# Gate scores, row places and the two normalisations of a graph attention and expert kernel, regrouped over the engines

## What was changed

Four things change in the batch loop, and the pipeline is one batch deeper at its front.

- The gate's bias is no longer added by VectorE into a tile `gate`. It is split once into three bf16 parts, and TensorE adds them in PSUM with one more matmul for each 128 rows; VectorE's `max` and `max_index` read the scores in PSUM.
- ScalarE makes both exponentials of a row's two scores in one activation and sums them by `accum_out`, in place of VectorE's `1 + egap`.
- Ranks and running base are added in one instruction into `posn`, whose last 8 columns are the next base.
- GpSimd computes the reciprocal roots of both normalisations in one chain of four instructions on 4 columns, at the end of its body; before there were two chains on 2 columns. The split of queries and keys and the addition of `bo` now come ahead of it. The statistics of the first normalisation are taken one batch earlier, and the load of `x` is one batch earlier too and stands behind the packing DMAs in SyncE's list.

```diff
-            pipeline(eng, body, -4, 4, (NB - 8) // 2, 2, NB + 3, chains)
+            pipeline(eng, body, -5, 4, (NB - 10) // 2, 2, NB + 3, chains)
...
-                if has(b, 4, NB):
-
-                    _, q = use(i, par, 4)
-                    ge_apart(sp, s_xn, b + 3)
-                    ge(sp, s_xb, b + 3)
-                    sp.dma_start(chunks(xin[:, q, :]), batch_of(x_v, b + 4)).then_inc(s_xin[q], DMA)
-                if isinstance(b, int) and b == -4:
-                    small_weights()
...
+                if has(b, 5, NB):
+
+                    _, q = use(i, par, 5)
+                    ge_apart(sp, s_xn, b + 4)
+                    ge(sp, s_xb, b + 4)
+                    sp.dma_start(chunks(xin[:, q, :]), batch_of(x_v, b + 5)).then_inc(s_xin[q], DMA)
+                if isinstance(b, int) and b == -5:
+                    small_weights()
...
-                if has(b, 3, NB):
-
-                    h, q = use(i, par, 3)
-                    ge_apart(pool, s_ln, b + 4)
-                    link(g.tensor_scalar(var_e[:, :], mv[:, q, :, 1], LN_EPS, None, ALU.add))
-                    link(g.tensor_tensor(rstd[:, q, :], var_e[:, :], neg_half[:, :], ALU.pow))
-                    link(g.tensor_tensor(shift[:, q, :], mv[:, q, :, 0], rstd[:, q, :], ALU.mult))
-                    g.tensor_tensor(shift[:, q, :], shift[:, q, :], minus1[:, :], ALU.mult).then_inc(s_rstd, 1)
-                    if isinstance(b, int) and b == -3:
-                        pool.wait_ge(s_w, DMA * 7)
-                    pool.wait_ge(s_xin[q], DMA * (h + 1))
-                    g.tensor_tensor(chunks(x1[:, tile_span((b + 3) * NC, NC)]), chunks(xin[:, q, :]),
-                                    bo_bc[:, :].unsqueeze(1).broadcast_to([P, NC, D]), ALU.add).then_inc(s_xb, 1)
...
                     link(g.tensor_tensor(part_of(q, 1), halves(qk), part_of(q, 0), ALU.subtract))
                     g.tensor_tensor(part_of(q, 2), halves(rest), part_of(q, 1),
                                     ALU.subtract).then_inc(s_parts, 1)
-                if has(b, -1, NB):
-
-                    ge_apart(pool, s_ln2, b)
-                    ge_apart(pool, s_x2, b - 1)
-                    link(g.tensor_scalar(var2[:, :], mv2[:, :, 1], LN_EPS, None, ALU.add))
-                    link(g.tensor_tensor(rstd2[:, :], var2[:, :], neg_half[:, :], ALU.pow))
-                    link(g.tensor_tensor(shift2[:, :], mv2[:, :, 0], rstd2[:, :], ALU.mult))
-                    g.tensor_tensor(shift2[:, :], shift2[:, :], minus1[:, :], ALU.mult).then_inc(s_rstd2, 1)
-
-            batches(pool, body, [(link, 2 * 9)])
+                if has(b, 3, NB):
+
+                    h, q = use(i, par, 3)
+                    if isinstance(b, int) and b == -3:
+                        pool.wait_ge(s_w, DMA * 7)
+                    pool.wait_ge(s_xin[q], DMA * (h + 1))
+                    g.tensor_tensor(chunks(x1[:, tile_span((b + 3) * NC, NC)]), chunks(xin[:, q, :]),
+                                    bo_bc[:, :].unsqueeze(1).broadcast_to([P, NC, D]), ALU.add).then_inc(s_xb, 1)
+                if has(b, 4, NB) or has(b, -1, NB):
+
+                    lo, hi = 0 if has(b, 4, NB) else NC, 2 * NC if has(b, -1, NB) else NC
+                    if has(b, 4, NB):
+                        ge_apart(pool, s_ln, b + 5)
+                        ge_apart(pool, s_xn, b + 4)
+                    if has(b, -1, NB):
+                        ge_apart(pool, s_ln2, b)
+                        ge_apart(pool, s_x2, b - 1)
+                    link(g.tensor_scalar(rstd[:, lo:hi], mv[:, lo:hi, 1], LN_EPS, None, ALU.add))
+                    link(g.tensor_tensor(rstd[:, lo:hi], rstd[:, lo:hi], neg_half[:, lo:hi], ALU.pow))
+                    link(g.tensor_tensor(shift[:, lo:hi], mv[:, lo:hi, 0], rstd[:, lo:hi], ALU.mult))
+                    g.tensor_tensor(shift[:, lo:hi], shift[:, lo:hi], minus1[:, lo:hi], ALU.mult).then_inc(s_rstd, 1)
+
+            batches(pool, body, [(link, 2 * 6)])
...
-                        ge_apart(act, s_rstd2, b - 1)
+                        ge_apart(act, s_rstd, b + 4)
                         for c in range(NC):
                             ins = s.activation(rows[:, q, c, 0, 0:D], x1[:, tile_span((b - 2) * NC + c, 1)],
-                                               ACT.Identity, bias=shift2[:, c:c + 1], scale=rstd2[:, c:c + 1])
+                                               ACT.Identity, bias=shift[:, NC + c:NC + c + 1],
+                                               scale=rstd[:, NC + c:NC + c + 1])
...
                         act.wait_ge(s_top, b - 1)
                         for c in range(NC):
-                            ins = s.activation(egap[:, c:c + 1], top[:, c, 0:1], ACT.Exp,
-                                               bias=top[:, c, 1:2], scale=-1.0)
+                            ins = s.activation(egap[:, c, :], top[:, c, 0:SLOTS], ACT.Exp, bias=top[:, c, 1:2],
+                                               scale=-1.0, accum_out=den2[:, c:c + 1])
...
+            def gate_bias():
+
+                link.count(v.memset(bg_rows[:, :], 0.0))
+                link(v.tensor_copy(bg_part[:, 0, :], bg_bc[:, :]))
+                link(v.tensor_tensor(bg_rest[:, 0, :], bg_bc[:, :], bg_part[:, 0, :], ALU.subtract))
+                link(v.tensor_copy(bg_part[:, 1, :], bg_rest[:, 0, :]))
+                link(v.tensor_tensor(bg_rest[:, 1, :], bg_rest[:, 0, :], bg_part[:, 1, :], ALU.subtract))
+                link(v.tensor_copy(bg_part[:, 2, :], bg_rest[:, 1, :]))
+                for k in range(3):
+                    v.tensor_copy(bg_rows[32 * k:32 * k + 1, :], bg_part[32 * k:32 * k + 1, k, :]).then_inc(s_bg, 1)
...
                     if m == 4 and last:
-                        ge_apart(dve, s_gin, b - 1)
-                        for c in range(NC):
-                            link.count(v.max(top[:, c, :], gate[:, c, :]))
+                        ge_apart(dve, s_gate, b - 1)
+                        for c in range(NC):
+                            link.count(v.max(top[:, c, :], psX[:, c * E:(c + 1) * E]))
...
                     if m == 7 and last:
-
-                        link.after()
-                        v.tensor_tensor(base[:, :], psR[:, NC * E:(NC + 1) * E], base[:, :], ALU.add).then_inc(s_rin, 1)
-                        dve.wait_ge(s_gexp, b - 1)
-                        link.count(v.tensor_scalar(den2[:, :], egap[:, :], 1.0, None, ALU.add))
-
+                        ge_apart(dve, s_rank, b - 1)
+                        ge(dve, s_rin, b - 2)
+                        v.tensor_tensor(posn[:, q2, :, :],
+                                        psR[:, 0:(NC + 1) * E].rearrange("p (c e) -> p c e", c=NC + 1),
+                                        posn[:, 1 - q2, NC, :].unsqueeze(1).broadcast_to([P, NC + 1, E]),
+                                        ALU.add).then_inc(s_rin, 1)
...
-                    if m == 1 and front:
-                        ge_apart(dve, s_ln, b + 3)
-                        ge_apart(dve, s_xin[q3], DMA * (h3 + 1))
-                        for c in range(NC):
-                            link.count(v.bn_stats(stats[:, c, :], xin[:, q3, c * D:(c + 1) * D]))
-                    if m == 3 and last:
-                        dve.wait_ge(s_gate, b - 1)
-                        v.tensor_tensor(gate[:, :, :], psX[:, 0:NC * E].rearrange("p (c e) -> p c e", c=NC),
-                                        bg_bc[:, :].unsqueeze(1).broadcast_to([P, NC, E]), ALU.add).then_inc(s_gin, 1)
+                    if m == 3 and front:
+                        ge_apart(dve, s_ln, b + 4)
+                        ge_apart(dve, s_xin[q4], DMA * (h4 + 1))
+                        for c in range(NC):
+                            link.count(v.bn_stats(stats[:, c, :], xin[:, q4, c * D:(c + 1) * D]))
...
-                    if m == 3 and front:
+                    if m == 5 and front:
                         link.after_apart()
-                        for c in range(NC):
-                            ins = v.bn_aggr(mv[:, q3, c, :], stats[:, c, :])
+                        ge_apart(dve, s_rstd, b + 4)
+                        for c in range(NC):
+                            ins = v.bn_aggr(mv[:, c, :], stats[:, c, :])
...
-                            link.count(v.max_index(topi[:, c, :], top[:, c, :], gate[:, c, :]))
+                            ins = v.max_index(topi[:, c, :], top[:, c, :], psX[:, c * E:(c + 1) * E])
+                            if c < NC - 1:
+                                link.count(ins)
+                        ins.then_inc(s_gin, 1)
...
-                    if m == 6 and last:
-                        dve.wait_ge(s_rank, b - 1)
-                        ge(dve, s_rin, b - 2)
-                        link.count(v.tensor_tensor(posn[:, :, :], psR[:, 0:NC * E].rearrange("p (c e) -> p c e", c=NC),
-                                                   base[:, :].unsqueeze(1).broadcast_to([P, NC, E]), ALU.add))
```

(64 more changed lines are left out.)

## The program it belongs to

```python
x = x + gnn(layernorm(x), adj, Wq, Wk, Wv, Wo, bo)
x = x + ffn(layernorm(x), Wg, bg, W1, b1, W2, b2)

# gnn: scores = q @ k.T / sqrt(16) + log(adj + 1e-6); softmax; @ v; @ Wo.T + bo

# ffn:
gate_scores = einsum('bsd,ed->bse', x, Wg) + bg
topk_scores, topk_idx = top_k(gate_scores, 2)
topk_probs = softmax(topk_scores)
combine = sum(topk_probs[..., None] * one_hot(topk_idx, 8), axis=-2)
for e in range(8):
    h = relu(x @ W1[e].T + b1[e])
    out = out + combine[..., e:e + 1] * (h @ W2[e].T + b2[e])
```

## Where the time went without the edit

| | before |
|---|---|
| median of 3 runs, us | 783.54 |
| lowest and highest, us | 780.43 and 783.68 |
| the profiled execution, us | 781.89 |
| its span, us | 780.2 |
| TensorE matmul busy | 678.1 us (87%) |
| VectorE busy | 590.9 us (76%) |
| ScalarE busy | 554.4 us (71%) |
| GpSimd busy | 569.9 us (73%) |

### Profiler output for the unedited kernel

How to read it: one execution, slowest core, us unless ns; L and a number is a source line. 1 busy time by engine, 2 the same in 40 slices (tenths; PEclk the granted TensorE clock), 3 DMA queues, 4 the chain that set the end, 5 groups by cost and what they waited for, 6 DMA issues and landing times.

```text
span 780.2 us, 28677 instructions
## 1 busy us (share of the span) xinstructions
PE 678.1 (87%) x7057; PEld 587.0 (75%) x7058; DVE 590.9 (76%) x1916; ACT 554.4 (71%) x1507; POOL 569.9 (73%) x707
## 2 busy tenths in 40 slices
PE   3589889898998989898898983799999999999993
PEld 1467777776776777677676752799999999999993
DVE  1479999999999999999999984365666566565552
ACT  3468788787878878788887761577777677677761
POOL 5645878788787878878787645376877878778685
PEclk9999999999999999999999995799999999999997
DMA  2867756464655646455564822254545545445453
GB/s 57 205 166 180 195 142 163 121 168 124 152 143 139 164 121 165 122 152 147 136 167 116 218 83 72 45 67 59 73 62 68 64 64 68 63 66 68 61 69 31
DMA packets 105667, 88.66 MB, mean 114 GB/s; under 512 B 12440, under 2 KB 90912, under 8 KB 105632
## 3 DMA queue, kind: packets, MB, share of 16 engines
q1 hardware_dynamic: 80960, 68.95, 34.2%
q0 software_dynamic: 24096, 19.03, 18.6%
q10 hardware_dynamic: 576, 0.27, 0.1%
HBM read 51.87 MB, written 36.32 MB: 113 GB/s over the span
## 4 chain that ended last, share of the span: by engine, by line
PE 32%; DMA 17%; issue 16%; POOL 15%; DVE 12%; SPq 3%; DVEq 2%; POOLq 1%; ACT 1%; ACTq 0%
DMA out<-yw,xr 7%; POOL routed_rows L543 6%; PE psS L1074 6%; PE psT L1074 5%; DMA kp<-qk_parts 5%; PE psR L1086 5%; PE psQ L1086 5%; DMA qk_parts<-parts 3%; DVE pT L781 3%; SPq L440 2%; PE psS L930 2%; PE psO L954 2%; POOL parts L566 1%; PE psT L939 1%; DMA xr<-routed_rows 1%
## 5 line engine op out<-in xcount | busy, mean ns | idle before, releaser
L592 POOL DMA_INDIRECT out<-yw,xr x136 | 211.6, 1556 | 77.8 <-DVE yw L904 39.5
L612 ACT ACTIVATE ex<-psS,nmax 128x256 f32<-128x256 f32 x512 | 215.4, 476 | 64.3 <-DVE nmax L743 59.2
L743 DVE TENSOR_REDUCE nmax<-psS 128x2 f32<-128x512 f32 x256 | 172.8, 675 | 35.8 <-PE psS L930 34.7
L543 POOL DMA_INDIRECT routed_rows<-rows,posi x128 | 127.1, 993 | 66.8 <-DVE posi L791 35.0
L781 DVE SCALAR_TENSOR_TENSOR pT<-adj_in,psT 128x512 f32<-128x512 f32 x256 | 170.7, 667 | 0.4 <-PE psT L939 0.4
L892 DVE TENSOR_SCALAR hT<-psT,b1T 128x128 f32<-128x128 f32 x272 | 82.8, 346 | 98.2 <-PE psT L1074 96.1
L939 PE MATMUL psT<-ident,ex 128*128 128x128 f32 x1024 | 155.3, 274 | 0.0
L939 PEld LDWEIGHTS psT<-ident,ex 128*128 128x128 f32 x1024 | 121.0, 141 | 4.0 <-issue 0.2
L930 PE MATMUL psS<-kp,qp 96*128 96x256 bf16 x512 | 99.7, 277 | 22.9 <-DMA kp<-qk_parts 22.0
L954 PE MATMUL psO<-pT,vaug 128*32 128x128 f32 x2048 | 83.0, 280 | 26.8 <-DVE pT L781 26.7
L694 ACT ACTIVATE hT<-psS,b1T 128x128 f32<-128x128 f32 x272 | 83.8, 359 | 13.7 <-issue 11.4
(11 more groups left out here) (134 smaller groups left out, 1102.1 us busy)
## 6 DMA issues: line engine op xcount, KB each, us to landing
qk_parts<-parts SPq DMA_DIRECT2D x32, 384.0 KB, 2.7
xr<-routed_rows SPq DMA_DIRECT2D x136, 65.0 KB
adj_in<-in_adj_t SPq DMA_DIRECT2D x32, 256.0 KB, 3.4
qp<-qk_parts SPq DMA_DIRECT2D x32, 192.0 KB
kp<-qk_parts SPq DMA_DIRECT2D x32, 192.0 KB
xin<-in_x SPq DMA_DIRECT2D x32, 128.0 KB, 3.2
qp<-qk_parts SPq DMA_DIRECT2D x32, 128.0 KB
kp<-qk_parts SPq DMA_DIRECT2D x32, 128.0 KB
```

Source lines behind the costliest of these rows:

```text
L543: g.indirect_dma_start(xs, bass.IndirectOffsetOnAxis(ap=posi[:, q, k:k + 1], axis=0), rows[:, q, c, s, :], None).then_inc(s_sc[q], DMA)
L592: g.indirect_dma_start(out, bass.IndirectOffsetOnAxis(ap=xr[:, v, D:D + 1].bitcast(U32), axis=0), yw[:, v, :], None, compute_op=ALU.add).t ...
L612: ins = s.activation(ex[:, m % 2, j * N:(j + 1) * N], psS[:, m % 2, j * N:(j + 1) * N], ACT.Exp, bias=nmax[:, m % 4, j:j + 1])
L743: v.tensor_reduce(nmax[:, (m + 2) % 4, :], psS[:, m % 2, :].rearrange("p (j k) -> p j k", j=2), AX.X, ALU.max, negate=True).then_inc(s_max, 1)
```

## Measured

The kernel now needs 2.0% more time.

| | before | after |
|---|---|---|
| median of 4 runs, us | 783.33 | 798.95 |
| lowest and highest, us | 780.43 and 783.68 | 794.09 and 802.40 |
| ratio of the times, 95% interval | | 1.0202 (1.0156 to 1.0248) |
| the profiled execution, us | 781.89 | 794.09 |
| its span, us | 780.2 | 792.4 |

The account below looks back on a forecast made before the run. The prediction took VectorE to bound the batch loop, at about 13.6 us a batch, until TensorE binds at about 12.2. It summed 26 + 5 - 2 - 9 to 20 us less: 763 us, likely within 752 to 776.

Parts of the forecast that it names:

- what the prediction had in its sum: Batch loop: 26 us off VectorE plus 5 us idle time, minus 2 and 9 us, making 20 us less.
- the bias addition: VectorE, batch loop: an instruction of 167 ns a batch leaves, counted in full as saved.
- one addition of ranks and base: VectorE, batch loop: one of the two additions leaves, 142 ns a batch counted as saved.
- the sum behind the exponentials: VectorE, batch loop: an instruction of 513 ns a batch, long for two columns, leaves and is saved.
- 0.82: VectorE, batch loop: us a batch saved by the three instructions taken off, 26 us over 32 batches.
- The 5 us for VectorE's idle time ahead of the maxima: Packed keys land one to two us earlier; a third of VectorE's 0.45 us a batch idle for scores is saved.
- The 9 us for a TensorE close behind: Batch loop: TensorE, with two more matmuls a batch, comes close behind VectorE; waits between them grow, losing 9 us.
- the 2 us for splitting the bias: Splitting the gate's bias once costs about 2 us.
- the counter-case: Batch loop: GpSimd and ScalarE waits add half a microsecond a batch, giving about 792 us; slower had chance 0.06.
- GpSimd waiting for ScalarE's cast: Counter-case, GpSimd: now split first, it stands waiting for the cast of queries and keys; no separate size.
- the single late chain: Counter-case, GpSimd: the late chain of roots holds back ScalarE's second normalisation and the exponentials behind it; no separate size.

## Review

### Why the prediction was wrong

The prediction was 20 us less, 763 us; the kernel became 15.6 us slower, 798.95 us. The main cause is the place of one DMA in SyncE's list, which the prediction did not put into its sum at all: with that DMA alone moved forward the kernel took 772.25 us. Taken one after the other, the moved load cost 26.7 us, the moved statistics 8.3, and what the prediction had in its sum saved 18.5.

**What failed: the moved load of `x`.** The prediction priced the instructions that left the engines and let the moved ones count for nothing. SyncE works through its list in order, and it stands at each wait. In the changed kernel the load of `x` stands behind the store of the query and key parts, behind the wait for that store to land (2.7 us) and behind six packing DMAs of 0.3 to 0.4 us each. It was issued 9.9 us ahead of VectorE's reading before, and 3.9 us ahead after, with 3.8 us to land. VectorE, which also works in order, stood up to 1.2 us in about every second batch, and the batch went from a steady 13.69 us to 14.17 on average. With the load alone moved to the place between the store and the wait for it, the kernel took 772.25 us and a batch 13.46: this one place in a list costs 26.7 us (21.9 between the two profiled executions). Of the 0.71 us a batch, 0.61 came back in the one group in which the statistics read `x` (2.21 to 1.60 us). The Trainium skill, "DMA: Bandwidth & Descriptors", section "Anatomy of one DMA — SWDGE (gpsimd) path", says that a semaphore wait happens on the issuing sequencer ahead of the dispatch; the trace agrees for SyncE's queue, where six packing issues and the load begin only after the store has landed at 316.53 us.

**What also failed: the moved statistics.** The prediction counted this move for nothing too. The change takes the first normalisation's statistics in group 3 instead of group 1 and aggregates them in group 5 instead of 3. Up to group 3's maxima TensorE sets the pace: from the row-place reduction to there a batch takes 3.74 us whether the 0.39 us of statistics stand in between (before) or not (after, with the load moved), and VectorE's standing ahead of these maxima is 0.35 us with them and 0.74 without. They had filled a gap, and now lengthen a group in which VectorE sets the pace. With the load ahead of the packing and the statistics back in groups 1 and 3, the kernel took 763.94 us, 8.3 us less than with the load alone moved, and the batch 13.10 us instead of 13.46. A busy share of 96% over the stretch hid that VectorE's free time lies in a few fixed places.

**What held: the savings.** That last kernel still has the bias on TensorE, ScalarE's sum, the joint addition, the single chain and the split ahead of it, and it is 18.5 us faster than the kernel before (ratio 0.977, 0.9744 to 0.9796). So 20 us was about right for what the prediction had in its sum, but in part by luck: its terms were off and made up for each other. VectorE's instructions begin before the one ahead has ended (maxima of 0.69 us are followed after 0.61 us). From its own start to the start of the next, the bias addition took 0.08 us instead of its 167 ns, one addition of ranks and base 0.06 instead of 142 ns, and the sum behind the exponentials 0.26 to 0.59, 0.47 on average, instead of 513 ns: together 0.61 us a batch instead of 0.82, and 0.59 were measured (13.69 to 13.10). Most of it, 0.47 us, came back in group 7, where that sum stood (1.91 to 1.44 us). The 5 us for VectorE's idle time ahead of the maxima were not there: TensorE's wait for the packed keys (6.5 us between 200 and 450 us before the change) vanished, but VectorE's wait for scores in that stretch stayed at 7.5 us, because most of it belongs to the opening of group 3 and not to the keys. The 9 us for a TensorE close behind cannot be seen either. Nor can the 2 us for splitting the bias: the split took 1.6 us on VectorE, at 31 us, and the first row-place reduction began at 71.0 us where it had been 72.0.

**What of the counter-case came true.** The prediction named as its way to a slower kernel GpSimd waiting for ScalarE's cast and the single late chain. GpSimd did wait 5.1 us in 250 for the cast, and 23.7 us for the second statistics, but neither was what made the kernel slower: with the load of `x` moved alone, the split still first and the chain still single and late, it took 772.25 us, and with the load left late and the chain taken apart into two it took 802.0 us, no less than with one.

### What to carry to other kernels

A DMA moved in a queue's list is a change of its own: read what waits stand ahead of it there, when the buffer is freed and when the reader comes, and compare that span with its time to land. Here the load found a place between a store and the wait for that store, where it held up the packing by 0.2 to 0.3 us only. And for an engine that is busy nearly all the time, look where in the loop its few idle places lie before moving an instruction from one group to another: here the same 0.39 us of statistics cost nothing in one group and, with their aggregation, 0.36 us a batch in others.

### What the runs showed of the hardware

The sum behind the exponentials, which left VectorE, took 155 to 672 ns for 128 x 2 elements in the kernel before, with a median of 540. In 25 of the 32 batches it ran beside GpSimd's last subtraction of the split and ended within 0.03 us of that subtraction's end, as the timeline shows twice. Beside GpSimd's power, in two batches, it took 0.16 us and ended well ahead of it:

```profile
301.77 1.16 POOL L566 TENSOR_TENSOR parts<-rest,parts 128x512 bf16<-128x512 f32 x1
...
302.46 0.49 DVE L771 TENSOR_SCALAR den<-egap 128x2 f32<-128x2 f32 x1
...
315.46 1.16 POOL L566 TENSOR_TENSOR parts<-rest,parts 128x512 bf16<-128x512 f32 x1
...
316.01 0.63 DVE L771 TENSOR_SCALAR den<-egap 128x2 f32<-128x2 f32 x1
...
439.34 0.72 POOL L573 TENSOR_TENSOR rstd<-var,neg_half 128x2 f32<-128x2 f32 x1
...
439.60 0.16 DVE L771 TENSOR_SCALAR den<-egap 128x2 f32<-128x2 f32 x1
```

GpSimd's subtraction ends at 302.93 and 316.62 us, VectorE's sum at 302.95 and 316.64. The Trainium skill, "SBUF — State Buffer", section "Who interferes with whom", says that a `tensor_scalar` of VectorE in a two-port mode and a GpSimd instruction shut each other out for a whole instruction; the trace agrees for the subtraction as far as these ends go, but not for the power, inside which the sum ran without standing. Which mode the sum was in no run here shows, and none tried the pair by itself. If it was this, most of what the removal of the sum gained was waiting, not work.

GpSimd's power grew from 719 ns on 2 columns to 1041 ns on 4, so that one on 4 columns spares 0.39 us of the 1.43 us that the two took. ScalarE's summing output brought an instruction of its own, 196 ns for each of the two exponentials (changed kernel, 200 to 450 us):

```profile
L661 ACT ACTIVATION_READ_ACCUMULATOR egap<-top 128x1 f32 x36 | 7.1, 196 | 0.0
```
